# Second graph stage: one exponential of the larger logit, two heads in the array's halves, row spreads two heads ahead

### Which function is being tuned?

```python
def _L1_gnn_ref(x, W_u, b_u, W_v, src, dst):
    s_u = x @ W_u.T + b_u
    s_v = x @ W_v.T
    e = s_u[src] + s_v[dst]
    e = jnp.where(e >= 0, e, 0.2 * e)
    m = jax.ops.segment_max(e, dst, num_segments=n_nodes)
    e_exp = jnp.exp(e - m[dst])
    denom = jax.ops.segment_sum(e_exp, dst, num_segments=n_nodes)
    probs = e_exp / denom[dst]
    xh = x.reshape(n_nodes, head_dim, num_heads)
    msg = xh[src] * probs[:, None, :]
    out = jax.ops.segment_sum(msg, dst, num_segments=n_nodes)
    return out.reshape(n_nodes, dim)
...
    xn = _layernorm(x, axis=-1)
    x = x + _L1_gnn_ref(xn, ...) + _L1_mix_ref(xn[None], ...)[0]
    x = x + _L1_ffn_ref(_layernorm(x, axis=-1)[None], ...)[0]
```

### What does the change do?

The row `su` and the two rows of shifts are split into three bfloat16 parts each, turned once for all heads and kept as rows (`su_rows`, `hs_rows`). A row is then spread by one product with a 0/1 selector (`pick_head`, filled by GpSimd in the first expert stage). VectorE makes the larger of the two logits from the row in PSUM, `su8` and the low row that ScalarE has copied to SBUF (`head_logits`); ScalarE makes one exponential of it in place; VectorE multiplies by the counts (`head_counted`). The sums of two heads go to output partitions 0 to 63 and 64 to 127 with `tile_position`; a pair is copied, turned and kept at once. The array of logits has four places for three heads in flight and one behind them. Head 5's maximum is cut into three parts around the message's norm, the maximum rows of heads 6 and 7 stand one product earlier, and 28 warming products stand where 8 stood. The block's last norm goes to VectorE altogether, and two of GpSimd's passes are made ahead, over `x_mix`.

```diff
+                if m == 0:
+                    link(pool.memset(pick_head, 0.0))
+                    for u in range(3):
+                        ins = pool.affine_select(out=pick_head, in_=pick_head, compare_op=ALU.not_equal, fill=1.0, base=-u * HEADS,
+                                                 pattern=[[-4 * HEADS, 2], [-1, HEADS], [0, P]], channel_multiplier=1)
+                        if u < 2:
+                            link(ins)
+                    ins.then_inc(S["pick_ready"], 1)
...
+            link(pool.tensor_tensor(x_mix[:], x_mix[:], xn_tok[:], ALU.add))
+            pool.tensor_tensor(x_mix[:], x_mix[:], row("m_b2", 0)[:, None, :].broadcast_to([P, NT, D]), ALU.add)\
+                .then_inc(S["mix1_base"], 1)
...
-            pool.wait_ge(S["mix1_normed"], NT)
-            link(pool.tensor_tensor(normed[:], normed[:], row("m_g2", 0)[:, None, :].broadcast_to([P, NT, D]), ALU.mult))
-            link(pool.tensor_tensor(normed[:], normed[:], row("m_b2", 0)[:, None, :].broadcast_to([P, NT, D]), ALU.add))
-            link(pool.tensor_tensor(normed[:], normed[:], xn_tok[:], ALU.add))
-            pool.tensor_tensor(normed[:], normed[:], x_mix[:], ALU.add).then_inc(S["mix1_added"], 1)
...
+            act.wait_ge(S["su_turned"], 1)
+            act.activation(su_rows, bank(4)[0:3 * HEADS, :], ACT.Copy).then_inc(S["su_rows"], 1)
...
-            def first_exponentials(h):
-                act.wait_ge(S["hr1_filled"], h + 1)
-                if h == 1:
+            def keep_low(h):
+                act.wait_ge(S["hr2_filled"], h + 1)
+                if h >= 2:
+                    act.wait_ge(S["logit_ready"], NT * (h - 1))
+                act.activation(low_row[h % 2], bank(4), ACT.Copy).then_inc(S["low_kept"], 1)
+            def head_exponentials(h):
+                for i in range(NT):
+                    act.wait_ge(S["logit_ready"], NT * h + i + 1)
+                    p1 = head_prob[h % 4][:, i, :]
+                    act.activation(p1, p1, ACT.Exp, bias=su2[:, i, h:h + 1]).then_inc(S["exp_ready"], 1)
+            def keep_pair(p):
+                act.wait_ge(S["hagg_filled"], p + 1)
+                if p:
+                    act.wait_ge(S["hT_filled"], p)
+                act.activation(head_T, bank(0), ACT.Copy).then_inc(S["hagg_kept"], 1)
+            for j in range(2):
+                up_tile(DEPTH * 8 + j, hidden2[:, j, :], ACT.Relu, 0.0)
+            act.wait_ge(S["hs_turned"], 1)
+            act.activation(hs_rows, gps[0:8 * HEADS, 0:NP], ACT.Copy).then_inc(S["hs_rows"], 1)
+            for h in range(HEADS):
+                keep_low(h)
+                head_exponentials(h)
+                if h < 2:
+                    up_tile(DEPTH * 8 + 2 + h, hidden2[:, 2 + h, :], ACT.Relu, 0.0)
+                if h == 2:
                     act.wait_ge(S["down_filled"], BANKS * (DEPTH + 1))
-                elif h:
-                    act.wait_ge(S["hagg_filled"], h - 1)
-                for i in range(NT):
-                    ins = act.activation(head_prob[h % 2][:, i, :], gps[:, 0:NP], ACT.Exp, bias=su[:, i, h:h + 1])
-                ins.then_inc(S["hr1_used"], 1)
-            def second_exponentials(h):
-                act.wait_ge(S["hr2_filled"], h + 1)
-                for i in range(NT):
-                    if h:
-                        act.wait_ge(S["prob2_taken"], NT * (GAT + h - 1) + i + 1)
-                    act.activation(head_prob2[:, i, :], bank(4), ACT.Exp, bias=su2[:, i, h:h + 1]).then_inc(S["exp_ready"], 1)
-            for j in range(4):
-                up_tile(DEPTH * 8 + j, hidden2[:, j, :], ACT.Relu, 0.0)
-                if j == 2:
-                    first_exponentials(0)
-            second_exponentials(0)
-            act.wait_ge(S["down_filled"], BANKS * (DEPTH + 1))
-            act.activation(normed[:], tiles(mps[:, 0:NT * D]), ACT.Copy).then_inc(S["down_kept"], 1)
-            for h in range(1, HEADS + 1):
-                if h < HEADS:
-                    first_exponentials(h)
-                    second_exponentials(h)
-                act.wait_ge(S["hagg_filled"], h)
-                if h > 1:
-                    act.wait_ge(S["hT_filled"], h - 1)
-                act.activation(head_T[:], mps[0:DH + 1, 0:NP], ACT.Copy).then_inc(S["hagg_kept"], 1)
+                    act.activation(normed[:], tiles(mps[:, 0:NT * D]), ACT.Copy).then_inc(S["down_kept"], 1)
+                if h % 2 and h >= 3:
+                    keep_pair(h // 2 - 1)
+            keep_pair(HEADS // 2 - 1)
...
+                if between:
+                    between()
...
+            def split(value, left, parts):
+                link(dve.tensor_copy(parts(0), value))
+                link(dve.tensor_tensor(left, value, parts(0), ALU.subtract))
+                link(dve.tensor_copy(parts(1), left))
+                link(dve.tensor_tensor(left, left, parts(1), ALU.subtract))
+                return dve.tensor_copy(parts(2), left)
+            split(su[:], rest[:, 0], lambda a: su_parts[:, :, a, :]).then_inc(S["uv_ready"], 1)
...
-            normalise(message, normed, stats_taken=True)
+            normalise(message, normed, stats_taken=True, between=lambda: head_max(5, 0, 2))
+            head_max(5, 2, 3)
             normT_half(att_T[:, 0, :], col("m_g1", 0, 0), col("m_b1", 0, 0))
-            for h in range(5, HEADS):
+            head_max(5, 3, NT)
+            for h in range(6, HEADS):
                 head_max(h)
             dve.wait_ge(S["hmax_done"], HEADS)
             link(dve.scalar_tensor_tensor(out=hmax[:], in0=hmax[:], scalar=NOEDGE / 2, in1=hmax[:], op0=ALU.is_gt, op1=ALU.mult))
             link(dve.tensor_tensor(hmax[:], hmax[:], sv[:], ALU.add))
             link(dve.scalar_tensor_tensor(out=hm_[:], in0=hmax[:], scalar=0.2, in1=hmax[:], op0=ALU.mult, op1=ALU.max))
-            dve.tensor_tensor(hs1[:], sv[:], hm_[:], ALU.subtract)
+            dve.tensor_tensor(hs[:, 0], sv[:], hm_[:], ALU.subtract)
             dve.tensor_scalar(su2[:], su[:], 0.2, None, ALU.mult)
-            dve.scalar_tensor_tensor(out=hs2[:], in0=sv[:], scalar=0.2, in1=hm_[:], op0=ALU.mult, op1=ALU.subtract)\
-               .then_inc(S["hshift_ready"], 1)
-            def keep_head(h):
-                dve.wait_ge(S["hT_filled"], h + 1)
-                ps = mps[:, 1024 + 512 * (h % 2):1024 + 512 * (h % 2) + NT * (DH + 1)]
-                dve.tensor_copy(head_sum[:, :, h, :], ps.rearrange("p (t c) -> p t c", t=NT)).then_inc(S["hT_kept"], 1)
-            for h in range(HEADS):
-                probabilities(NT * (GAT + h), head_prob[h % 2], lambda i: head_prob2[:, i, :])
-                if h == 0:
-                    dve.wait_ge(S["down_kept"], 1)
-                    normalise(normed, normed, ready="mix1_normed")
-                if h >= 2:
-                    keep_head(h - 2)
-            for h in range(HEADS - 2, HEADS):
-                keep_head(h)
-            dve.wait_ge(S["hT_kept"], HEADS)
+            link(dve.scalar_tensor_tensor(out=hs[:, 1], in0=sv[:], scalar=0.2, in1=hm_[:], op0=ALU.mult, op1=ALU.subtract))
+            split(hs[:], rest[:], lambda a: hs_parts[:, :, :, a, :].rearrange("p t u h -> p u t h")).then_inc(S["hshift_ready"], 1)
+            link(dve.tensor_scalar(su8[:], su[:], 0.8, None, ALU.mult))
+            def head_logits(h):
+                dve.wait_ge(S["hr1_filled"], h + 1)
+                dve.wait_ge(S["low_kept"], h + 1)
+                if h == 3:
+                    dve.wait_ge(S["down_filled"], BANKS * (DEPTH + 1))
+                if h >= 4:
+                    dve.wait_ge(S["hagg_filled"], h // 2 - 1)
+                for i in range(NT):
+                    ins = dve.scalar_tensor_tensor(out=head_prob[h % 4][:, i, :], in0=gps[:, 0:NP], scalar=su8[:, i, h:h + 1],
+                                                   in1=low_row[h % 2], op0=ALU.add, op1=ALU.max)
+                    ins.then_inc(S["logit_ready"], 1)
+            def head_counted(h):
+                for i in range(NT):
+                    dve.wait_ge(S["exp_ready"], NT * (GAT + h) + i + 1)
+                    p1 = head_prob[h % 4][:, i, :]
+                    dve.scalar_tensor_tensor(out=p1, in0=p1, scalar=1.0, in1=count_src[:, i, :],
+                                             op0=ALU.min, op1=ALU.mult).then_inc(S["prob_ready"], 1)
+            def keep_pair(p):
+                dve.wait_ge(S["hT_filled"], p + 1)
+                ps = bank(2).rearrange("p (t h c) -> p t h c", t=NT, h=2)
+                dve.tensor_copy(head_sum[:, :, 2 * p:2 * p + 2, :], ps[:, :, :, 0:DH + 1]).then_inc(S["hT_kept"], 1)
+            head_logits(0)
+            head_logits(1)
+            head_counted(0)
+            head_logits(2)
+            head_counted(1)
+            dve.wait_ge(S["down_kept"], 1)
+            norms[0] += 1
+            for i in range(NT):
+                ins = dve.bn_stats(stats[:, i, :], normed[:, i, :])
+            link(ins)
+            for i in range(NT):
```

(146 more changed lines are left out.)

### Where does the old version spend its time?

How to read it: one execution, slowest core, us unless ns; L and a number is a source line. 1 busy time by engine, 2 the same in 40 slices (tenths; PEclk the granted TensorE clock), 3 DMA queues, 4 the chain that set the end, 5 groups by cost and what they waited for, 6 DMA issues and landing times.

```text
span 916.8 us, 13713 instructions
## 1 busy us (share of the span) xinstructions
PE 782.3 (85%) x4221; PEld 575.5 (63%) x4221; DVE 482.3 (53%) x1290; ACT 296.0 (32%) x609; POOL 133.8 (15%) x119
## 2 busy tenths in 40 slices
PE   5777788998999899989989899496899798869990
PEld 3333346786678667855768799366575354668880
DVE  4888873336444534450252222368659996623335
ACT  1466544413341334213012222001149580113320
POOL 4000001010101010104040000410008400510004
PEclk9999999999999999999999999899999799989995
DMA  9900001000300030021215543420002000196612
GB/s 347 368 11 0 0 5 42 1 0 1 138 1 1 0 139 1 1 73 65 92 58 196 201 187 124 135 96 0 1 1 93 0 1 1 53 336 221 218 36 85
DMA packets 31157, 76.24 MB, mean 83 GB/s; under 512 B 2937, under 2 KB 21506, under 8 KB 27138
## 3 DMA queue, kind: packets, MB, share of 16 engines
q1 hardware_dynamic: 29186, 70.34, 21.3%
q0 software_dynamic: 1920, 5.25, 1.8%
HBM read 60.52 MB, written 15.06 MB: 82 GB/s over the span
## 4 chain that ended last, share of the span: by engine, by line
PE 62%; DVE 18%; POOL 5%; issue 5%; DMA 4%; ACT 4%; DVEq 2%; SPq 1%; ACTq 0%; POOLq 0%
PE mps L1319 33%; PE gps L1638 8%; PE gps L1319 6%; PE mps L1730 3%; PE mps L1331 3%; PE gps L1397 3%; POOL expert_in L498 2%; PE gps L1361 2%; DVE arena L931 2%; DMA ff_w<-in_moe_w 2%; DVE arena L1190 2%; PE mps L1343 1%; DVE graph L888 1%; DVE arena L935 1%; POOL graph L506 1%
## 5 line engine op out<-in xcount | busy, mean ns | idle before, releaser
L1319 PE MATMUL mps<-q_T,ff_w 128*128 128x128 f32 x800 | 97.9, 280 | 10.2 <-issue 10.1
L1319 PEld LDWEIGHTS mps<-q_T,ff_w 128*128 128x128 f32 x800 | 95.4, 195 | 16.1 <-issue 14.9
L1638 PE MATMUL gps<-ff_w,att_T 128*128 128x256 f32 x400 | 92.7, 381 | 0.1
L931 DVE TENSOR_TENSOR arena<-arena 128x640 f32<-128x640 f32 x55 | 52.2, 961 | 72.9 <-ACT arena L619 62.3
L1319 PE MATMUL mps<-normed_T,ff_w 128*128 128x512 f32 (+1 forms) x288 | 82.3, 441 | 3.4 <-DVE normed_T L818 2.7
L1319 PE MATMUL mps<-ff_w,arena 128*128 128x256 f32 x360 | 79.0, 381 | 4.3 <-ACT arena L554 4.3
L1638 PEld LDWEIGHTS gps<-ff_w,att_T 128*128 128x128 f32 x400 | 73.5, 191 | 8.8 <-ACT att_T L721 0.3
L1319 PEld LDWEIGHTS mps<-ff_w,arena 128*128 128x128 f32 x360 | 68.1, 190 | 14.2 <-ACT arena L554 5.3
L1397 PE MATMUL gps<-graph 128*128 128x512 bf16 x352 | 64.1, 308 | 13.9 <-DVE graph L888 7.6
L419 POOL TENSOR_SCALAR var_eps<-mv 128x5 f32<-128x5 f32 x14 | 3.8, 268 | 462.5 <-DVE mv L803 458.5
L1152 DVE TENSOR_SCALAR att_T<-mps,moe_b 128x128 f32<-128x128 f32 x100 | 32.5, 348 | 73.5 <-PE mps L1319 73.4
(11 more groups left out here) (315 smaller groups left out, 1197.9 us busy)
## 6 DMA issues: line engine op xcount, KB each, us to landing
ff_w<-in_moe_w SPq DMA_DIRECT2D x16, 1024.0 KB, 6.9
ff_w<-in_moe_w SPq DMA_DIRECT2D x32, 512.0 KB, 5.2
ff_w<-in_ff_w SPq DMA_DIRECT2D x8, 1024.0 KB, 10.9
expert_out<-arena SPq DMA_DIRECT2D x36, 128.0 KB, 1.7
mix_w<-in_mix_w SPq DMA_DIRECT2D x4, 1024.0 KB, 4.9
expert_in<-arena SPq DMA_DIRECT2D x1, 3456.0 KB, 25.3
expert_out<-arena SPq DMA_DIRECT2D x1, 3456.0 KB, 30.3
graph<-expert_in SPq DMA_DIRECT2D x1, 2432.0 KB, 10.3
```

Of the source, the lines that this page charges most:

```text
L931: dve.tensor_tensor(p1[:, i, :], p1[:, i, :], p2(i), ALU.max).then_inc(S["prob2_taken"], 1)
L1319: ins = pe.matmul(out[:, c:c + w], lhsT, rhs[:, c:c + w], start=(n == 0), stop=(n == len(pairs) - 1))
L1638: ins = pe.matmul(gps[:, 512:512 + D], hid_chunk[:, j, :], wd[:, j, :], start=(j == 0), stop=(j == J - 1))
```

### How long did it take before?

| | before |
|---|---|
| time, median of 3 runs | 920.4 us |
| the profiled execution's own time | 918.48 us |
| its span | 916.8 us |
| PE (TensorE) busy | 782.3 us, 85% |
| DVE (VectorE) busy | 482.3 us, 53% |
| ACT (ScalarE) busy | 296.0 us, 32% |
| POOL (GpSimd) busy | 133.8 us, 15% |
| L1730, sums over sources, x160 | 48.1 us, 458 ns each |
| L931, larger of two exponentials, x55 | 52.2 us, 961 ns each |
| L935, product with the counts, x55 | 46.5 us, 862 ns each |
| VectorE's pass over one tile in a steady head, start to start | 0.735 us (738.54, 739.28, 740.02) |
| VectorE's parts of the block's last norm | 1.73 (statistics), 0.45 (aggregates), 1.70 us (normalising) |
| GpSimd's four passes over `normed`, ends | 710.9 (begun at 693.5), 714.3, 717.6, 721.0 us |

### What happened to the run time?

New time over old: 0.9874, so faster.

The change takes the kernel from 920.52 us (4 runs, 919.99 to 923.69) to 911.24 us (4 runs, 909.83 to 912.83). The ratio is 0.9874, with a 95% interval of 0.9843 to 0.9906. It is faster, by 9.3 us or 1% between the medians; the ratio's interval allows 8.7 to 14.5 us, with its middle at 11.6. A later run of the same changed kernel on another occasion gave 911.70 us.

What follows compares the result with a forecast made beforehand. VectorE was to set the pace of the head stage, 74 us from first spread to last turn. Sum: 920.4 - 18.5 (stage) - 5 (front) + 3 (GpSimd's passes) + 3 (hops, interlocks) = 902.9; predicted 903 us, range 894 to 910.

Steps and rivals of the forecast that it cites:

- TensorE's 8.4 us a head: Head stage before: two spreads of about 1.3, a turn of 0.5 and 5.5 us of sums bind a steady head.
- VectorE's passes and waits: First spread of shifts to last turn: VectorE sets the pace, 74 us in all, 18.5 less than before.
- later hops and imperfect interlocks: Head stage: later hops through ScalarE and imperfect interlocks between engines add 3 us.
- The logit passes: Head stage: counted among VectorE's 80 passes of 0.735 us, 58.8 us together.
- The norm: The block's last norm, within VectorE's 74 us: 5.6 us.
- The wait for the second low row: Start of the head stage: VectorE waits 1.6 us for this row.
- after the last product: End of the head stage: the last keep and turn take 3 us.
- The front: Ahead of the first spread: about 5 us returned, against 2 to 4 us of possible delay from GpSimd's passes.
- Moving GpSimd's two passes ahead: Before the stage fills: the two passes may hold up `split` and the first row, 2 to 4 us.
- the cheaper rows and the filled gap in the norm: Front: cheaper maximum rows and head 5's maximum in the norm's gap return about 5 us.
- The clock in the stage: Changed stage: a clock that falls while TensorE waits may lengthen the turns; no separate size given.
- Halves after each other: Pair sums: run serially, TensorE's 13 us a pair fit under VectorE's 15; only the last pair shows, some 6 us.

### Why was the prediction half right?

The prediction was 903 us (894 to 910), a gain of 17.5 us. Measured were 911.2 and 911.7 us, 9.3 us less than before: the direction was right, the size about half, and the median lies 1 us above the range (the middle of the ratio, 11.6 us of gain, would lie inside it).

**The main cause.** In the kernel before, VectorE and GpSimd took turns in the head stage, and ending that brings nearly the whole gain by itself. With that alone (the block's last norm finished by VectorE, GpSimd's four passes over `normed` gone and two made ahead over `x_mix`) the kernel before took 912.7 us, 8.3 us less of the 9.3. These rows of the kernel before show it: GpSimd's first pass, two stretched passes of VectorE and the first undisturbed one behind them.

```profile
693.52 17.39 POOL L523 TENSOR_TENSOR normed<-normed,rows 128x1280 f32<-128x1280 f32 x1 [1.82 <-DVE normed L807]
...
714.95 3.33 DVE L935 SCALAR_TENSOR_TENSOR arena<-arena,graph 128x640 f32<-128x640 f32 x1
...
718.20 3.50 DVE L931 TENSOR_TENSOR arena<-arena 128x640 f32<-128x640 f32 x1
...
721.62 0.81 DVE L935 SCALAR_TENSOR_TENSOR arena<-arena,graph 128x640 f32<-128x640 f32 x1
```

With the two before them, begun at 708.3 and 711.5, four of VectorE's passes with both sources in SBUF lasted 13.3 us (708.3 to 721.6) where 2.9 are normal. The Trainium skill, "SBUF — State Buffer", section "SBUF: two separate sides", says of the port pair that VectorE and GpSimd share: "The shared pair is an exclusive lock, not a bandwidth split", and that a VectorE operation with two SBUF inputs takes it. The traces agree: these passes waited for passes of GpSimd (3.2 to 3.35 us each), while in the changed kernel with the four passes put back a block of five logits, which read PSUM and SBUF, kept its 4.04 us beside one.

**The second part.** The prediction also said that TensorE's 8.4 us a head would no longer bound the stage, as pairs are summed in the time of one head. That holds: 40 products of a pair took 5.6 us at the high clock, and VectorE sets the pace, with 7.8 us a head. With GpSimd's four passes put back and all else changed the kernel took 913.8 us, 7.2 less than before. The parts do not add up: 8.3 and 7.2 alone, 9.3 together. Once the turns are gone a head takes TensorE 8.36 us in the old order and VectorE 7.8 in the new one, so that the second part finds only half a microsecond a head; and together they open the costs below. What it does bring rests on the halves working together: with the two heads of a pair summed one after the other and all else changed the kernel took 918.8 us. What one exponential and the cheaper spreads are worth by themselves no run shows.

**The step that failed: VectorE's passes and waits were added up to 74 us from the first spread of the shifts to the last turn (transposition).** It was 80.1 us (92.3 before), a gain of 12.2 in place of 18.5; the 3 us that the sum set aside for later hops and imperfect interlocks cover half of the difference. Four terms were mis-sized. The logit passes, which read PSUM, take 0.79 us and not 0.735: 2.3 us over 40. The norm takes 6.3 us, as its two passes take 2.07 each: 0.7. The wait for the second low row was 3.5 us, not 1.6; the hidden tile ahead of it ran at the low clock, and in a second execution, with that tile at the high clock, the wait was 2.2. So 1.3 of these 1.9 us go with the clock. And after the last product it was 5.8 us, not 3: a pair's sums start only with the second head's first product and need 5.6 us at the high clock, while that head's products take 3.7; the sum counted the copy and the turn and left out the sums. Here they took 6.9 us, as they began at the low clock. That is 2.8 us. The first spread with its copy (2.1 us, not 2.7) and the pairs' copies (1.2, not 2) give about 1.4 us back.

**The front: a gain of 2 us was forecast, and 0 to 1.7 came.** Moving GpSimd's two passes ahead was seen as a risk of 2 to 4 us, and it was met. The new split of `su` ran into them, with 1.18 and 2.70 us for operations of 0.20, what stands behind it on VectorE came late, and TensorE waited. From the stage's first norm to the first spread of the shifts it was 71.1 us before, 71.1 and 69.4 in two executions of the changed kernel, and 67.4 with the two passes made later; that kernel took 909.1 us beside 911.7, with overlapping intervals. The passes thus cost 2.0 to 3.7 us here, and the cheaper rows and the filled gap in the norm are worth 3.7 us; 5 had been put down.

**The gate: nothing was forecast, and 2.1 us were lost** from the last turn to the first scatter in the first profiled execution, 0.1 in the second. The 20 small products of the gate took 4.3 us at the low level of the clock, 1.2 GHz, in the first and 2.3 in the second. Why the clock was low in one and high in the other no run shows, for both had waited alike in the head stage: TensorE was busy 57 of 80 us there at a granted clock of 0.83 in the first, and 55 of 79 at 0.85 in the second.

**The clock in the stage fell with TensorE's work,** from 0.96 to 0.86 and 0.89 in the front and from 0.94 to 0.87 and 0.89 in the head part. The prediction named this in a subordinate clause and put no number on it. With products of zeros put into TensorE's waits, and nothing else changed, the clock rose to 0.96 and 0.97 and the kernel took 908.4 us. That is 3 us less, less than the 4 to 8 expected, and within overlapping intervals, so that what the low clock costs is not shown beyond that.

**Ahead of the stage 2.4 us were added.** 0.55 of them are in the change: the two constants that GpSimd now makes at the start move its first norm from 8.18 to 8.73 us, in every execution of a kernel that has them. The rest cannot be put down to the change: two executions of the same changed kernel differ by 4.8 us there.

**Halves after each other: 6 us, for the last pair alone, had been said to show.** With the two heads of a pair summed one after the other 7 us showed, and not there alone: 4.6 us behind the last product, and 3.5 because the next head's row stood behind 12 us of sums in TensorE's order. That TensorE's work of a pair fits under VectorE's says nothing of the order in which it stands.

### What carries over to other kernels?

When an engine's mean time of one operation is longer than that of an undisturbed one (0.96 us against 0.82 here), look for the rows that carry the excess before counting operations: here two engines took turns, and giving GpSimd's passes to VectorE was worth nearly as much as the whole rewrite of the stage (8.3 of 9.3 us). Work moved to GpSimd is best laid beside VectorE operations that read PSUM, and not beside a short two-source operation that others wait for (2.70 us in place of 0.20). In a sum for a stage that is paced by another engine, count the tail (last input to last output) and the start as dependent chains, and expect that TensorE's clock may fall where it is relieved (0.94 to 0.87 here).

### What did the runs show of the hardware?

- GpSimd is the one to wait while VectorE runs two-source passes back to back: its first pass over `normed` took 17.39 us in the kernel before, where the later ones took 3.2 to 3.35, and it ended only at 710.9, after VectorE had read from PSUM at 708.07. After that the two alternated one for one.
- A VectorE pass over 640 float32 columns took 0.735 us with two SBUF sources and 0.79 us as `scalar_tensor_tensor` with one source in PSUM. ScalarE's exponentials came every 0.71 us before, when they read PSUM, and every 0.80 us in place; as the logits that they work on come every 0.79 us, this does not show that one in place is slower.
- Products of 64 output rows in the two halves of the array, issued alternately, overlap almost fully: 40 took 5.61 us, as 20 with 33 rows did before (5.57); with one half's 20 behind the other's they took 9.96 us, all at a granted clock of 1.00. The Trainium skill, "TensorEngine Tiling (Array Packing)", section "Key Properties", says that tiles operate independently, and the trace agrees.
